# Routing and dispatch of a mixture of experts in steps beside the cross-attention, with pages given to experts chunk by chunk

**Profiler page.** One profiled execution on the slowest core, in us unless ns is written; L12 is line 12 of the kernel. 1 busy time (PEld: TensorE's weight loads), 2 busy tenths in 40 slices (PEclk: granted clock), 3 DMA queues, 4 the chain that ended last, 5 costly groups with the idle time before them and its releaser, 6 DMA issues.

```text
span 2408.0 us, 41985 instructions
## 1 busy us (share of the span) xinstructions
PE 1902.6 (79%) x8986; PEld 1291.3 (54%) x8987; DVE 1564.8 (65%) x3272; ACT 1228.1 (51%) x2376; POOL 1244.9 (52%) x946
## 2 busy tenths in 40 slices
PE   6992999989889898989984465647699998999800
PEld 2330555555555565668864332424587886788600
DVE  5886999999999999866657833333333332333288
ACT  3675877768777787645441122222255554555400
POOL 0002989778787787501111177777555554555500
PEclk9995999999999999989995587878899999999955
DMA  4234331321312213199102022222467667756487
GB/s 152 93 158 190 101 102 45 97 76 63 97 45 94 96 47 95 53 328 335 56 27 83 2 106 106 103 106 103 139 196 220 188 198 210 222 157 159 149 315 280
DMA packets 167418, 324.59 MB, mean 135 GB/s; under 512 B 21521, under 2 KB 112658, under 8 KB 156306
## 3 DMA queue, kind: packets, MB, share of 16 engines
q1 hardware_dynamic: 88114, 168.14, 21.7%
q10 hardware_dynamic: 51552, 78.65, 11.0%
q0 software_dynamic: 27648, 76.58, 8.9%
HBM read 173.60 MB, written 149.69 MB: 134 GB/s over the span
## 4 chain that ended last, share of the span: by engine, by line
PE 49%; DVE 16%; issue 11%; POOL 11%; ACT 5%; DMA 4%; DVEq 1%; ACTq 1%; SPq 0%; POOLq 0%
PE psum L1231 11%; POOL d_rows L597 10%; DVE arena L1412 7%; PE psum L1243 6%; PE psum L998 5%; PE psum L965 5%; PE psum L1224 3%; DMA arena<-d_outs 3%; PE psum L906 2%; PE psum L1101 2%; PE psum L1117 2%; DVE arena L1429 2%; PE psum L909 2%; ACT arena L694 2%; PE psum L1014 2%
## 5 line engine op out<-in xcount | busy, mean ns | idle before, releaser
L1412 DVE TENSOR_TENSOR_SCAN arena<-psum,arena 128x512 f32<-128x512 f32 x512 | 621.8, 1265 | 36.3 <-ACT psum L721 29.1
L550 POOL TENSOR_TENSOR arena<-arena 128x2048 f32<-128x2048 f32 x128 | 580.6, 4537 | 0.1
L604 POOL DMA_INDIRECT d_outs<-arena x320 | 307.2, 960 | 259.6 <-issue 128.5
L721 ACT ACTIVATE psum<-arena,a_neg 128x512 f32 (+1 forms) x512 | 350.3, 688 | 128.6 <-DVE arena L1412 125.0
L998 PE MATMUL psum<-arena,s_ident 128*128 128x512 f32 x768 | 405.5, 611 | 0.0
L965 PEld LDWEIGHTS psum<-s_ident,arena 128*128 128x128 f32 x2048 | 242.9, 145 | 303.1 <-ACT arena L694 114.2
L965 PE MATMUL psum<-s_ident,arena 128*128 128x128 f32 x2048 | 312.5, 283 | 72.0 <-ACT arena L694 54.0
L1231 PE MATMUL psum<-arena 128*128 x1280 | 335.7, 385 | 10.7 <-DMA arena<-in_experts 8.8
L1720 DVE TENSOR_TENSOR arena<-arena,psum 128x128 f32<-128x128 f32 x320 | 92.1, 288 | 337.4 <-ACT arena L838 329.3
L597 POOL DMA_INDIRECT d_rows<-arena x256 | 249.5, 975 | 91.6 <-issue 81.2
L694 ACT ACTIVATE arena<-psum,s_ct 128x512 f32<-128x512 f32 x384 | 259.2, 676 | 46.5 <-PE psum L965 34.7
(11 more groups left out here) (187 smaller groups left out, 2785.1 us busy)
## 6 DMA issues: line engine op xcount, KB each, us to landing
d_rows<-arena SPq DMA_DIRECT2D x40, 1056.0 KB, 11.5
arena<-d_rows ACTq DMA_DIRECT2D x320, 132.0 KB
arena<-d_bc SPq DMA_DIRECT2D x128, 256.0 KB, 3.2
arena<-d_outs ACTq DMA_DIRECT2D x32, 1024.0 KB, 7.3
arena<-in_experts SPq DMA_DIRECT2D x64, 384.0 KB
arena<-d_delta SPq DMA_DIRECT2D x9, 1024.0 KB, 4.8
arena<-d_xc SPq DMA_DIRECT2D x9, 1024.0 KB, 7.9
arena<-d_sz SPq DMA_DIRECT2D x9, 1024.0 KB, 7.0
```

The costliest lines, as they stand in the source:

```text
L550: nc.gpsimd.tensor_tensor(c_dbx[:, n % 2, :].rearrange("p (g t) -> p g t", g=DG), c_u[:, c % 2, :].rearrange("p (g t) -> p g t", g=DG), b, ...
L604: pool.indirect_dma_start(d_outs, bass.IndirectOffsetOnAxis(ap=e_idx[b], axis=0), e_o[b], None).then_inc(e_st[b], 16)
L721: nc.scalar.activation(psum[:, DA + g % DA_BANKS, :], c_delta[:, c % 2, g * CHUNK:(g + 1) * CHUNK], ACT.Exp, scale=a_neg[:, g, n:n + 1]).t ...
L1412: nc.vector.tensor_tensor_scan(c_h[:, n % HSLOTS, g, :], psum[:, DA + g % DA_BANKS, :], c_dbx[:, n % 2, g * CHUNK:(g + 1) * CHUNK], c_carr ...
```

**Starting point.**

| what | before |
|---|---|
| median of 3 runs | 2407.82 us (2405.0 to 2415.01) |
| profiled execution | 2409.93 us, span 2408.0 us |
| PE / DVE / ACT / POOL busy | 79% / 65% / 51% / 52% |
| chain that ended last | PE 49%, DVE 16%, issue 11%, POOL 11% |
| mean granted TensorE clock | 0.894 |

**Computes.**

```python
x = x + L0_attn(layernorm(x))                 # selective scan, 512 channels, 16 states
x = x + L0_xattn(layernorm(x), ctx, ctx)      # 16 heads of 16 channels, 64 keys
x = x + L0_ffn(layernorm(x))

def _route(xf, router_w, e_bias):             # 64 experts in 8 groups, 8 chosen
    scores = sigmoid(xf @ router_w.T)
    sb = scores + e_bias
    grp = top_k(sb.reshape(S, 8, 8), 2)[0].sum(-1)
    gidx = top_k(grp, 4)[1]                   # 4 groups of 8 stay
    ...
    topk_idx = top_k(masked, 8)[1]
    w = take_along_axis(scores, topk_idx, axis=1)
    return topk_idx, w / (w.sum(-1, keepdims=True) + 1e-20)

def _L0_ffn(xf):
    shared = silu(xf @ sh_gate_w) * (xf @ sh_up_w) @ sh_down_w   # hidden 512
    topk_idx, w = _route(xf, router_w, e_bias)
    ...                                       # rows sorted by expert
    h = silu(ragged_dot(sorted_x, gate_w)) * ragged_dot(sorted_x, up_w)   # hidden 128
    o = ragged_dot(h, down_w) * w             # 32,768 rows of 256
    return shared + zeros_like(xf).at[tok].add(o)
```

**Change tried.** Routing is cut into parts of a chunk of 4 tiles, each placed at a step offset of the tile loop: root at step 6, normalise 8, turn 9, logits 10, groups 11, order 12, choose 13, ranks and pages 14, slots 15, weights 18, each chunk 4 steps after the one before. Pages (tiles of 128 rows of `d_rows`) are no longer laid out by expert from the total counts: after each chunk an expert that needs more pages takes the next free ones (`r_pages`). Two tables, of expert and of first row for each of the 320 expert tiles, are built at the end (`r_tables`), and ScalarE reads the row from the table for every tile load. 14 of 32 tiles are sent in steps 16 to 33, inside the cross-attention, and the other 18 at every second step from 34 on; the shared expert runs in steps 34 to 65. There are three row buffers rather than two, and the expert ring has 11 places rather than 12. The cross-attention's normalisation moves from VectorE to ScalarE, its turned rows and its query share one PSUM bank, and the bank so freed takes the routing. The comparison that finds each choice's weight moves from the shared expert's loop to the expert loop (3 operations of 128x512 for a tile of tokens, in 32 of the 40 passes), and the index for the scatter is now taken by a minimum with a bound.

```diff
-RING = 12
+RING = 11
...
+DROWS = 3
...
+        S_STEP = TILES + 2
+        X_BANK, R_BANK = 0, 1
+        R_ROOT, R_NORM, R_TURN, R_LOGITS, R_GROUPS, R_ORDER, R_CHOOSE, R_RANK, R_SLOTS, R_WEIGHTS = 6, 8, 9, 10, 11, 12, 13, 14, 15, 18
+        SENT = [i for i in range(R_SLOTS + 1, S_STEP) if i % QT != 3]
+        SENT += [S_STEP + 2 * n for n in range(TILES - len(SENT))]
+        STEPS = range(-2, SENT[-1] + 1)
+
+        def chunk_at(i, offset):
+
+            return (i - offset) // QT if (i - offset) % QT == 0 and 0 <= (i - offset) // QT < CHUNKS else None
+
+        def shared_at(i):
+
+            k = i - S_STEP
+            return divmod(k, SG) if 0 <= k < CHUNKS * SG else (None, None)
+
+        def sent_at(i):
+            return SENT.index(i) if i in SENT else None
...
+            for n, view in enumerate((r_eidi, r_rowi)):
+                sp.dma_start(d_eid[n, :].rearrange("(p i) -> p i", p=P), view).then_inc(r_eid_st, 16)
+            sp.wait_ge(r_eid_st, 2 * 16)
+            for n, view in enumerate((r_eid, r_row)):
+                sp.dma_start(view, d_eid[n:n + 1, :]).then_inc(r_eid_ld, 16)
...
-            pool.wait_ge(e_wt, SLOT_TILES // ZEROS * 16)
-            with pool.Fori(0, TILES // 2) as i:
-                for b in range(2):
-                    wait_apart(pool, d_idx_ok[b], i + 1, ld_x[0], 2 * 16)
-                    pool.wait_ge(d_row_ok[b], i + 1)
+            for i in STEPS:
+                if i == SENT[0]:
+                    pool.wait_ge(e_wt, SLOT_TILES // ZEROS * 16)
+                if in_range(i + 2, TILES):
+                    pool.wait_ge(x_xn_ok, i + 3)
+                    nc.gpsimd.tensor_tensor(res[:, i + 2, :], res[:, i + 2, :], x_bo, ALU.add).then_inc(x_bo_ok, 1)
+                j = sent_at(i)
+                if j is not None:
+                    b = j % DROWS
+                    pool.wait_ge(r_slot_ok, j // QT + 1)
+                    pool.wait_ge(d_idx_ok[b], j // DROWS + 1)
+                    pool.wait_ge(d_row_ok[b], j // DROWS + 1)
                     for k in range(TOPK):
-                        pool.indirect_dma_start(d_rows, bass.IndirectOffsetOnAxis(ap=r_idx[:, b, k:k + 1], axis=0),
+                        pool.indirect_dma_start(d_rows, bass.IndirectOffsetOnAxis(ap=r_sloti[:, j, k:k + 1], axis=0),
                                                 d_row[b][:, k, :], None).then_inc(d_sent[b], 16)
...
+            def x_norm(j):
+
+                wait_from_one(act, x_tp_ok, j)
+                nc.scalar.activation(x_xn, res[:, j, :], ACT.Identity, bias=shift[:, j:j + 1],
+                                     scale=rstd[:, j:j + 1]).then_inc(x_xn_ok, 1)
...
+            def d_copies(j):
+
+                b = j % DROWS
+                act.wait_ge(r_xn_ok, j // QT + 1)
+                if j == DROWS - 1:
+                    act.wait_ge(e_wt, SLOT_TILES // ZEROS * 16)
+                wait_from_one(act, d_sent[b], j // DROWS * (TOPK * 16))
+                rows = r_xn[:, j, :].rearrange("p (o d) -> p o d", o=1).to_broadcast([P, TOPK, D])
...
+            for i in STEPS:
+                r = chunk_at(i, R_TURN)
+                x_turn(i)
+                if r is not None:
+                    r_turned(r, 0)
+                    r_turned(r, 1)
+                s, g = shared_at(i)
+                if s is not None:
+                    d_gate(s, g)
+                s, half = shared_turn_at(i)
+                if s is not None:
+                    d_turned(s, half)
+                if chunk_at(i, R_ROOT) is not None:
+                    r_root(chunk_at(i, R_ROOT))
+                if chunk_at(i, R_LOGITS) is not None:
+                    r_scores(chunk_at(i, R_LOGITS))
+                if sent_at(i) is not None:
+                    d_copies(sent_at(i))
...
+            def e_load(it, t):
+                first = act.value_load(r_row[0:1, bass.ds(it * EB + t, 1)], min_val=0, max_val=SLOTS - P)
+                act.dma_start(e_xs[t % EB], d_rows[bass.ds(first, P), :]).then_inc(e_ld[t % EB], 16)
...
-                    act.dma_start(e_xs[t % EB], d_rows[bass.ds(it * (EB * P) + (t + EB) * P, P), :]).then_inc(e_ld[t % EB], 16)
+                    e_load(it, t + EB)
...
-                wait_from_one(pe, x_xnT_ok, j)
+                wait_from_one(pe, x_qT_ok, j)
...
+            def r_ranks(r):
+
+                pe.wait_ge(r_rt_ok, r + 1)
+                pe.wait_ge(r_xnT_ok, min(r + 2, CHUNKS) * KD)
+                pe.wait_ge(r_sc_ok, r + 1)
+                half = r % 2
+                mm(psum[:, R_BANK, QT * EXPERTS:(QT + 1) * EXPERTS], s_ones[:, :], r_acc[:, (1 - half) * QT, :],
+                   start=True, stop=True)
+                mm(psum[:, R_BANK, 0:QT * EXPERTS], r_before, flat(r_m[:, half]), start=True, stop=False)
+                mm(psum[:, R_BANK, 0:QT * EXPERTS], s_ones[:, :], flat(r_acc[:, half * QT:(half + 1) * QT, :]), start=False,
+                   stop=True).then_inc(r_rank_ok, 1)
...
+                for part, j in (("ranks", 0), (x_rows, i + 2), ("turn", 0), (x_probs, i), (x_query, i + 2), (x_mixed, i - 1), (x_values, i),
+                                (x_out, i - 1), ("logits", 0), ("turn", 1), (x_score, i + 2)):
+                    if part == "turn":
+                        if chunk_at(i, R_TURN) is not None:
+                            r_turned(chunk_at(i, R_TURN), j)
+                    elif part == "logits":
+                        if chunk_at(i, R_LOGITS) is not None:
+                            r_logits(chunk_at(i, R_LOGITS))
+                    elif part == "ranks":
+                        if chunk_at(i, R_RANK) is not None:
+                            r_ranks(chunk_at(i, R_RANK))
+                    elif in_range(j, TILES):
+                        part(j)
...
+            def r_pages(r):
+
+                rows = slice(r * QT, (r + 1) * QT)
+                dve.wait_ge(r_rank_ok, r + 1)
+                ranks = psum[:, R_BANK, 0:QT * EXPERTS].rearrange("p (j e) -> p j e", e=EXPERTS)
+                all_q = lambda row: row.rearrange("p (o e) -> p o e", o=1).to_broadcast([P, QT, EXPERTS])
+                tt(r_val[:, rows, :], ranks, all_q(r_old), ALU.add)
+                tt(r_late, ranks, all_q(r_bound), ALU.is_ge)
...
+                v.link(ts(r_cnti, r_cnti, SHIFT, None, ALU.arith_shift_right))
+                v.link(nc.vector.tensor_copy(r_had[:, r + 1, :], r_cnti))
+                v.link(tt(r_new[:, r, :], r_had[:, r + 1, :], r_had[:, r, :], ALU.subtract))
+                v.link(nc.vector.tensor_tensor_scan(r_move, s_ones[:, 0:EXPERTS], r_new[:, r, :],
+                                                    r_used[:, EXPERTS - 1:EXPERTS], ALU.mult, ALU.add))
+                nc.vector.tensor_copy(r_used, r_move)
+                v.link(tt(r_first[:, r, :], r_move, r_new[:, r, :], ALU.subtract))
+                v.link(tt(r_move, r_first[:, r, :], r_had[:, r, :], ALU.subtract))
+                v.link(ts(r_move, r_move, float(P), 1.0, ALU.mult, ALU.add))
+                v.link(tt(r_move, r_move, r_old, ALU.subtract))
+                ts(r_bound, r_had[:, r + 1, :], float(P), None, ALU.mult)
+                v.link(stt(r_junk, r_new[:, r, :], 0.0, r_move, ALU.is_gt, ALU.mult))
+                v.link(tt(r_old, r_old, r_junk, ALU.add))
...
+            def r_slots(r):
+
+                rows = slice(r * QT, (r + 1) * QT)
+                v.link(tt(r_late, r_late, r_move.rearrange("p (o e) -> p o e", o=1).to_broadcast([P, QT, EXPERTS]), ALU.mult))
+                v.link(tt(r_val[:, rows, :], r_val[:, rows, :], r_late, ALU.add))
+                v.link(tt(r_val[:, rows, :], r_val[:, rows, :], r_m[:, r % 2], ALU.mult))
...
+            def extras(i):
+
+                for part, offset in ((r_moments, R_ROOT), (r_pages, R_RANK), (r_groups, R_GROUPS), (r_slots, R_SLOTS),
+                                     (r_norm, R_NORM), (r_order, R_ORDER), (r_choose, R_CHOOSE), (r_weights, R_WEIGHTS)):
+                    if chunk_at(i, offset) is not None:
+                        part(chunk_at(i, offset))
+                        if part == r_weights and chunk_at(i, offset) == CHUNKS - 1:
+                            r_tables()
+                if sent_at(i) is not None:
+                    d_places(sent_at(i))
+
+            for i in STEPS:
+                if chunk_at(i, R_ROOT) == 0:
+                    dve.wait_ge(ld_r, R_LOADS * 16)
+                if in_range(i + 1, TILES):
+                    x_soft(i + 1)
...
+                extras(i)
+                for part, j in ((x_mix, i), (x_moments, i - 2), (x_add, i - 1)):
+                    if in_range(j, TILES):
+                        part(j)
+                s, g = shared_at(i)
+                if s is not None:
+                    d_hidden(s, g)
+                    if g == 0 and s:
+                        d_add(s - 1)
...
-                nc.vector.tensor_copy(e_idx[t % EB], e_xs[t % EB][:, D:D + 1].bitcast(I32)).then_inc(e_ix_ok, 1)
```

(191 more changed lines are left out.)

336 lines of the change are left out of this document (157 added, 179 removed).

**Estimate beforehand.** It took TensorE to bound the cross-attention, then serial routing, then GpSimd's sends up to 1700 us. Its terms summed as 2408 - 267 + 70 + 20 + 10 = 2241 us, say 2240, between 2180 and 2300.

**Outcome.** New time over old: 1.0074, so slower.

| what | before | after |
|---|---|---|
| median of 4 runs, us | 2409.86 | 2427.68 |
| range, us | 2405.0 to 2415.01 | 2424.84 to 2430.57 |
| profiled span, us | 2408.0 | 2428.8 |
| last cross-attention product starts | 1255.0 | 1317.4 |
| sends to `d_rows`, first to last start | 1382.3 to 1712.0 | 1173.4 to 1558.5 |

The ratio of the changed kernel to the kernel before is 1.0074, 95% interval 1.0059 to 1.0089. The last send starts 1712.0 - 1558.5 = 153.5 us earlier, but the expert loop, from its first scatter to its last, takes 721.4 us rather than 551.8: 169.6 us more, 2.26 us a tile instead of 1.73. The first scatter is 148.7 us early and the last one 20.9 us late. That is the whole difference of the spans, 20.8 us.

What follows compares the result with a forecast made beforehand.

Steps and rivals of the forecast that it cites:

- The serial routing and 14 of 32 sends leave the path, 267 us less: Between cross-attention and last send: 128 us of serial routing removed, 139 us of sends taken out of the later stretch.
- The cross-attention grows by 90 us: Cross-attention: steps take 9.2 us rather than 6.5 for some 26 steps, 70 us, plus 20 us of TensorE stalls.
- The 20 us in it for stalls of TensorE: Cross-attention: TensorE's turns, logits and ranks and ScalarE's changes between exponential, sigmoid and root stall TensorE another 20 us.
- 18 sends at 9.9 us stay behind it, 179 us: After the last cross-attention tile: 18 of 32 sends remain, at 9.9 us a tile, 179 us.
- The expert loop pays 10 us for 320 table reads and 96 comparisons: Expert loop: one table read a tile in ScalarE's idle time and 96 comparisons on VectorE cost 10 us.
- The way to a slower end: Expert loop: reads in ScalarE's chain cost 0.9 us for each of 320 tiles, 288 us; about 2518 us; slower end 0.05.
- its expert term: Expert loop: the 10 us added to the forecast sum for table reads on ScalarE and comparisons on VectorE.

**Why the prediction was wrong.**

The main cause of the measured outcome is the table read on ScalarE behind its wait for VectorE's index. In the changed kernel it costs 147 us (2427.7 us with it, 2280.4 with fixed addresses), and the comparisons that moved into the expert loop add 26 to 44 us. Together they cost 173 us (2427.7 against 2254.6 with neither), more than the 153.5 us by which the earlier dispatch brings the last send forward.

- *The serial routing and 14 of 32 sends leave the path, 267 us less.* The mechanism holds. The first send starts at 1173.4 us, not 1382.3. But the last one before the change starts at 1712.0 us, while the prediction counted to 1700, the last long piece in the chain of waits; a send there took 10.3 us a tile.
- *The cross-attention grows by 90 us (VectorE shares its steps with the routing).* It grew by 62: its last product starts at 1317.4 us rather than 1255.0, with VectorE busy 57 of 60 us. Right in kind, 28 us too large. A likely part of the excess is that all 128 us of the serial routing were counted as VectorE's work, while VectorE was busy for 98 of them; this was not tested. The 20 us in it for stalls of TensorE by its routing matmuls and by ScalarE's changes of function came from no row, and no run takes them apart.
- *18 sends at 9.9 us stay behind it, 179 us.* They took 1558.5 - 1317.4 = 241 us. At that point 162 of the 256 indirect DMAs were still to come, 20 tiles, and each took 12 us. A send may wait for its row copy, which stands in ScalarE's order among the shared expert's steps: GpSimd stood idle 30 us for seven such copies, and ScalarE 137 us for the shared expert's matmuls on TensorE (L1235). Nearly all of the rest is the sends' own pace, 0.96 us and 0.30 us before the next, 10.1 us a tile. In all, the stretch up to the last send gained 153.5 us where 267 - 90 = 177 were forecast: a term off by a seventh.
- *The expert loop pays 10 us for 320 table reads and 96 comparisons.* This is the step that failed. The loop pays 169.6 us. The prediction allowed 10 us for reads and comparisons together, because it took ScalarE's idle time (106 us before its last copy) as room for the read. That idle time was not free at the place where the read stands: the read comes after VectorE's index and before the gate that VectorE's next product needs, so all of its 0.76 us lengthen a ring of waits, which at 2.07 us is longer than TensorE's 1.73 a tile.
- *The way to a slower end: the read stands in ScalarE's chain at 0.9 us a tile, 2518 us.* The right mechanism, given a small chance (0.05 for any slower end), and too dear: with the table and its read put alone into the kernel before, the kernel took 2537.2 us beside 2407.4, which is 0.41 us a tile. By an estimate from the two lengths, the ring without the read's 0.76 us is 1.31 us, so that the first 0.42 us of the read only fill the slack up to TensorE's 1.73, and 0.34 us a tile, 109 us, remain; most of the other 21 us is what stays with the read ahead of its wait too (18 us), and its cause is open. The Trainium skill, "DMA: Bandwidth & Descriptors", section "Latency and other measured facts", gives a floor of about 600 ns for `tensor_load`. Here the load of a table entry into a register took 279 ns (median of 320), so the measurement decides; with the arithmetic and checks up to the DMA's issue it was 0.76 us.
- What shows that the read's place, and not its work, is most of the cost: with the read moved ahead of the wait and nothing else changed the kernel took 2301.7 us, 126 us less, and in the kernel before the same move takes the table's cost from 129.7 to 17.9 us.

The 96 comparisons (with their products and sums) were priced as next to nothing too, within the same 10 us. Each is 0.68 us on VectorE. Beside the read they cost 43.5 us, 0.45 us each, since VectorE's index waits behind them and ScalarE behind the index, as the chain of waits shows; with fixed addresses they cost 25.8 us, 0.27 each. With both gone the loop takes 552.3 us, as before, and the kernel 2254.6. That is 154 us below the kernel before beside it (2408.2): what the earlier dispatch is worth by itself, and 24 us above the forecast without its expert term, 2408 - 177 = 2231 us.

**What to carry to other kernels.**

Idle time of an engine says nothing on whether a new instruction is free: follow the loop of waits that it stands in, and compare the ring's length with the engine that bounds the loop. A read into a register, which the instruction stream does itself, belongs ahead of a wait that it doesn't need, where it runs beside queued work: that move took 126 us off in one kernel here and 111 in the other. When a change frees one stage and adds a little to each turn of the longest loop, price the turn first: here 0.53 us times 320, 170 us, was worth more than the whole gain of 154.

**What the runs showed of the hardware.**

- A read of a table entry on ScalarE took 0.28 us for the register load and, with the arithmetic behind it, 0.76 us up to the start of the DMA's issue; the issue itself took 0.36 us, in the stream, with or without the table.
- The stream's own reads overlap the engine's computing: with the read ahead of its wait, one began at 1851.4 us while two copies ran until 1851.97. In the profile they are not counted as busy, and show only as "issue" before the next activation (379 us of it in the changed kernel) and as ACTq in the chain.
- An operation of 0.68 us on VectorE, on an engine busy for 83.5 of 200 us in the run with fixed addresses (1800 to 2000 us), still cost 0.27 us.
